# Second norm's deviation chain: its middle on ScalarE in three slots, guess and reciprocal on VectorE

**Profile.** One profiled execution on the slowest core, in us unless ns is written; L12 is line 12 of the kernel. 1 busy time (PEld: TensorE's weight loads), 2 busy tenths in 40 slices (PEclk: granted clock), 3 DMA queues, 4 the chain that ended last, 5 costly groups with the idle time before them and its releaser, 6 DMA issues.

```text
span 853.8 us, 19936 instructions
## 1 busy us (share of the span) xinstructions
PE 774.1 (91%) x7214; PEld 643.2 (75%) x7232; DVE 658.6 (77%) x1514; ACT 439.7 (52%) x921; POOL 485.9 (57%) x598
## 2 busy tenths in 40 slices
PE   6997799999999898778789999999999888999886
PEld 4766678888877676556468888888878788889875
DVE  3542768787878888667989999998888776978874
ACT  3532355565665565556555555555544543544542
POOL 1411566776777666554345666566555676657541
PEclk9999999999999999899889999999999999999988
DMA  8486889688767764336332222222200020011222
GB/s 275 137 250 197 160 125 153 130 135 140 128 112 132 120 96 89 79 85 123 76 79 55 54 54 55 53 55 54 54 2 10 2 71 8 29 56 56 83 83 77
DMA packets 105308, 79.63 MB, mean 93 GB/s; under 512 B 43261, under 2 KB 101967, under 8 KB 104947
## 3 DMA queue, kind: packets, MB, share of 16 engines
q1 hardware_dynamic: 101850, 74.17, 41.5%
q10 hardware_dynamic: 3360, 4.18, 1.5%
HBM read 27.03 MB, written 12.97 MB: 47 GB/s over the span
## 4 chain that ended last, share of the span: by engine, by line
PE 62%; DVE 17%; issue 5%; SPq 2%; ACT 2%; DMA 2%; POOL 1%; ACTq 0%; POOLq 0%; DVEq 0%
PE a_misc L88 13%; PE a_pair L88 11%; PE a_s L1009 7%; PE a_pair L796 4%; PE a_s L772 4%; PE a_pair L814 4%; PE a_pair L970 3%; PE a_s L770 3%; PE a_pair L955 3%; PE a_s L932 2%; PE a_pair L1108 2%; PE a_s L88 2%; DVE c_z L1515 1%; PE a_pair L817 1%; SPq L697 1%
## 5 line engine op out<-in xcount | busy, mean ns | idle before, releaser
L1413 DVE TENSOR_REDUCE a_nm<-a_s 128x2 f32<-128x512 f32 (+1 forms) x192 | 127.2, 678 | 56.3 <-PE a_s L772 55.6
L1924 POOL TENSOR_TENSOR c_hidden<-c_hid,c_hidden 128x256 fp32r<-128x256 f32 x128 | 96.0, 750 | 115.2 <-DVE c_hid L1653 114.8
L1174 ACT ACTIVATE a_pT<-a_pair 128x512 f32<-128x512 f32 x192 | 113.7, 597 | 86.4 <-PE a_pair L796 79.1
L1269 ACT ACTIVATE a_pT<-a_pair 77x512 f32<-77x512 f32 x128 | 76.1, 594 | 141.6 <-PE a_pair L955 137.1
L1009 PE MATMUL a_s<-c_w,c_hidden 128*128 128x256 f32 x768 | 117.4, 292 | 0.0
L88 PE MATMUL a_pair<-c_fxh,c_w 128*128 128x256 f32 x512 | 100.7, 289 | 13.9 <-DVE c_hid L1653 13.9
L1831 POOL TENSOR_SCALAR_AFFINE_SELECT a_pT<-a_pT 128x256 f32<-128x256 f32 (+1 forms) x192 | 91.6, 495 | 33.0 <-ACT a_pT L1174 32.6
L1009 PEld LDWEIGHTS a_s<-c_w,c_hidden 128*128 128x128 f32 x768 | 98.9, 190 | 0.4 <-issue 0.4
L88 PEld LDWEIGHTS a_pair<-c_fxh,c_w 128*128 128x128 f32 x512 | 79.2, 191 | 16.8 <-DVE c_hid L1653 16.7
L796 PE MATMUL a_pair<-a_sq,a_sk 98*128 98x256 bf16 (+1 forms) x512 | 76.6, 254 | 7.1 <-ACT a_pT L1174 7.0
L1653 DVE TENSOR_SCALAR c_hid<-a_pair,ff_b_col 128x256 f32<-128x256 f32 x128 | 61.3, 479 | 25.8 <-ACT c_hidden L1295 25.6
(11 more groups left out here) (258 smaller groups left out, 2143.5 us busy)
## 6 DMA issues: line engine op xcount, KB each, us to landing
a_sq<-a_parts SPq DMA_DIRECT2D x96, 128.0 KB, 4.4
a_sk<-a_parts SPq DMA_DIRECT2D x96, 128.0 KB, 4.6
a_sq<-c_parts SPq DMA_DIRECT2D x96, 128.0 KB
x<-in_xT SPq DMA_DIRECT2D x16, 256.0 KB, 6.1
res<-in_x SPq DMA_DIRECT2D x16, 256.0 KB, 5.6
out<-g_fin SPq DMA_DIRECT2D x16, 256.0 KB, 2.1
a_sk<-kc_parts SPq DMA_DIRECT2D x96, 38.5 KB
fold_rows<-x_fold ACTq DMA_DIRECT2D x1, 2496.0 KB, 9.9
```

The costliest lines, as they stand in the source:

```text
L1174: nc.scalar.activation(pT[g % NPT][:], stps[g % 2][:], ACT.Exp).then_inc(s_exp, 1)
L1269: nc.scalar.activation(pT[g % NPX][0:SC], st_ps[0:SC, :], ACT.Exp).then_inc(c_exp, 1)
L1413: nc.vector.tensor_reduce(nm[c % 2][:, QT * heads[0] + qt:QT * heads[-1] + qt + 1:QT], sps[g % 2][:].rearrange("p (h k) -> p h k", h=len(h ...
L1924: nc.gpsimd.tensor_tensor(hl(m), hid[n % NHID][:], f32(hh(m)), ALU.subtract).then_inc(c_hl, 1)
```

**Timings so far.**

| what | value |
|---|---|
| time, median of 3 runs | 856.72 us (854.1 to 860.8) |
| profiled execution: its time, its span | 855.65 us, 853.8 us |
| granted TensorE clock, mean | 0.967 |
| TensorE busy (matmul) | 774.1 us, 91% |
| VectorE busy | 658.6 us, 77% |
| ScalarE busy | 439.7 us, 52% |
| GpSimd busy | 485.9 us, 57% |
| chain that ended last | TensorE 62%, VectorE 17%, issue 5%, ScalarE 2% |

**Task.**

```python
def layernorm(x, gamma, beta):
    mean = jnp.mean(x, axis=-1, keepdims=True)
    std = jnp.sqrt(jnp.sum((x - mean) ** 2, axis=-1, keepdims=True) / (d - 1))
    return gamma * (x - mean) / (std + EPS) + beta
...
h = layernorm(x + multihead(x, x, x, ..., causal=True), ln1_g, ln1_b)
h = layernorm(h + multihead(h, encoding, encoding, ..., causal=False), ln2_g, ln2_b)
ff = jax.nn.relu(h @ ff_w1.T + ff_b1) @ ff_w2.T + ff_b2
return layernorm(h + ff, ln3_g, ln3_b)
```

**Modification.** For each element VectorE keeps the variance and the first guess of the root (slot 6) and the reciprocal (now slot 2, with the centring behind it). The rest of the chain goes to ScalarE as 12 activations on 128 x 1 or 128 x 2: five in slot 7, five in slot 0, two in slot 1. The ScalarE scaling moves from slot 2 to slot 3, the GpSimd shift from slot 3 to slot 4. Three constants are written once.

```diff
+            def root_next(c):
+                act.wait_ge(c_dev, 2 * (c + 1))
+                nc.scalar.activation(sq2[:], y2[:], ACT.Square, scale=math.sqrt(-ROOT_SLOPE)).then_inc(c_root, 1)
+                act.wait_ge(c_root, 5 * c + 1)
+                for qt in range(QT):
+                    last = nc.scalar.activation(pr2[:, qt:qt + 1], v2[:, qt:qt + 1], ACT.Identity, scale=sq2[:, qt:qt + 1], bias=rootc[:, 0:1])
+                last.then_inc(c_root, 1)
+                act.wait_ge(c_root, 5 * c + 2)
+                for qt in range(QT):
+                    last = nc.scalar.activation(nx2[:, qt:qt + 1], pr2[:, qt:qt + 1], ACT.Copy, scale=y2[:, qt:qt + 1])
+                last.then_inc(c_root, 1)
+
+            def root_last(c):
+                act.wait_ge(c_root, 5 * c + 3)
+                nc.scalar.activation(hf2[:], nx2[:], ACT.Square, scale=math.sqrt(0.5))
+                for qt in range(QT):
+                    last = nc.scalar.activation(ng2[:, qt:qt + 1], v2[:, qt:qt + 1], ACT.Copy, scale=nx2[:, qt:qt + 1])
+                last.then_inc(c_root, 1)
+                act.wait_ge(c_root, 5 * c + 4)
+                for qt in range(QT):
+                    last = nc.scalar.activation(cr2[:, qt:qt + 1], v2[:, qt:qt + 1], ACT.Identity, scale=hf2[:, qt:qt + 1], bias=rootc[:, 1:2])
+                last.then_inc(c_root, 1)
+
+            def root_dev(c):
+                act.wait_ge(c_root, 5 * (c + 1))
+                for qt in range(QT):
+                    last = nc.scalar.activation(dev2[:, qt:qt + 1], ng2[:, qt:qt + 1], ACT.Identity, scale=cr2[:, qt:qt + 1], bias=rootc[:, 2:3])
+                last.then_inc(c_dev2, 1)
...
                 if s == 0:
                     fx_high(n - 5)
+                    root_last(n - 4)
                 if s == 1:
+                    root_dev(n - 4)
                     centred_scale(n + 3, z1, c_zr, c_z, t.rstd)
                     cross_part_one(n + 2)
-                if s == 2:
+                if s == 3:
                     centred_scale(n - 4, z2, c_z2r, c_z2, rstd2)
-                if s == 3:
                     cross_part_two(n + 2)
...
                 if s == 7:
                     cross_shift_high(n)
                     cross_o_high(n - 2)
+                    root_next(n - 3)
...
-            def deviation(c, step):
...
+            def deviation(c):
+                n = QT * c
+                dve.wait_ge(c_agg, QT * (c + 1))
+                nc.vector.tensor_scalar(v2[:], t.mv[:, n:n + QT, 1], D / (D - 1.0), TINY, ALU.mult, ALU.max).then_inc(c_dev, 1)
+                dve.wait_ge(c_dev, 2 * c + 1)
+                nc.vector.tensor_scalar(y2[:].bitcast(I32), v2[:].bitcast(I32), -0.5, ROOT_BITS, ALU.mult, ALU.add).then_inc(c_dev, 1)
+
+            def reciprocal2(c):
+                dve.wait_ge(c_dev2, c + 1)
+                nc.vector.reciprocal(rstd2[:, QT * c:QT * (c + 1)], dev2[:])
...
-                if s == 0:
-                    deviation(n - 4, 2)
+                if s == 2:
+                    reciprocal2(n - 4)
                     centred2(n - 4)
...
-                if s in (6, 7):
-                    deviation(n - 3, s - 6)
+                if s == 6:
+                    deviation(n - 3)
...
-                if s == 3:
+                if s == 4:
                     shifted_rows2(n - 4)
-                if s == 4:
                     cross_part_three(n + 2)
```

More of the change, by code:

```diff
@@ L1 @@
+import math
 from contextlib import ExitStack
@@ L506, in causal_cross_feed_gated @@
     stat, stat2, stat3 = (sb(n, [P, 6], F32) for n in ("stat", "stat2", "stat3"))
-    v2, y2, q2, w2_ = (sb(n, [P, QT], F32)[:] for n in ("var2", "root2", "prod2", "dev2"))
+    v2, y2, sq2, pr2, nx2, hf2, ng2, cr2, dev2 = (sb(n, [P, QT], F32) for n in ("var2", "root2", "square2", "prod2", "next2", "half2", "neg2",
+                                                                                    "corr2", "dev2"))
+    rootc = sb("rootc", [P, 3], F32)
     rstd2 = sb("rstd2", [P, NT], F32)
@@ L584, in causal_cross_feed_gated @@
              "av", "tr", "rc", "on", "nt", "oh", "ol", "y", "res", "stat", "agg", "dev", "z2", "z2r", "h2", "ht2",
-             "kept", "fxh", "fxl", "up", "hh", "hid", "hl", "down", "fres", "fstat", "fagg", "rest_dev", "fdev")
+             "kept", "fxh", "fxl", "up", "hh", "hid", "hl", "down", "fres", "fstat", "fagg", "rest_dev", "fdev", "root", "dev2")
     (c_z, c_zr, c_h, c_ht, c_xh, c_xl, c_q, c_p1, c_r1, c_p2, c_p3, c_s, c_max, c_mt, c_mh, c_ml, c_st, c_exp, c_av, c_tr,
      c_rc, c_on, c_nt, c_oh, c_ol, c_y, c_res, c_stat, c_agg, c_dev, c_z2, c_z2r, c_h2, c_ht2,
-     c_kept, c_fxh, c_fxl, c_up, c_hh, c_hid, c_hl, c_down, c_fres, c_fstat, c_fagg, c_rest_dev, c_fdev) = (sem("c_" + n) for n in names)
+     c_kept, c_fxh, c_fxl, c_up, c_hh, c_hid, c_hl, c_down, c_fres, c_fstat, c_fagg, c_rest_dev, c_fdev, c_root, c_dev2) = (sem("c_" + n) for n in names)
     g_wqg, g_row = sem("g_weights"), sem("g_row")
@@ L1210, in centred_scale @@
                 last.then_inc(done, 1)
+            def root_next(c):
+                if not real(c):
+                    return
+                act.wait_ge(c_dev, 2 * (c + 1))
[9 more added lines that the diff above has]
+            def root_last(c):
+                if not real(c):
+                    return
+                act.wait_ge(c_root, 5 * c + 3)
[8 more added lines that the diff above has]
+            def root_dev(c):
+                if not real(c):
+                    return
+                act.wait_ge(c_root, 5 * (c + 1))
+                for qt in range(QT):
+                    last = nc.scalar.activation(dev2[:, qt:qt + 1], ng2[:, qt:qt + 1], ACT.Identity, scale=cr2[:, qt:qt + 1], bias=rootc[:, 2:3])
+                last.then_inc(c_dev2, 1)
             def cross_x_high(c):
@@ L1475, in next_weight_low @@
                                                ALU.mult, ALU.subtract).then_inc(s_wl, 1)
+            for i, v in enumerate((-ROOT_SHIFT, -1.5, EPS)):
+                nc.vector.memset(rootc[:, i:i + 1], v)
             for v in nm:
```

**Estimate beforehand.** TensorE was taken to bound the steady rounds, VectorE only the edges. Gains of 1, 2 and 2.5 us against 1 us for ScalarE: 856.7 - 5.5 + 1 = 852 us, with 845 to 858 us holding it 8 times in 10.

**After the run.** The kernel needs nearly the same time, 0.32% less.

The kernel after takes 855.88 us (median of 20 runs, 852.44 to 858.44), the kernel before 859.18 us (median of 20 runs, 854.1 to 862.89): ratio 0.9968, 95% interval 0.9954 to 0.9983. That is about 2.7 us less by the ratio, 3.3 us by the two medians. The profiled execution took 857.31 us, with a span of 855.4 us. That is more than the one of before (853.8 us): the profiled execution of before was among its shortest and the one of after among its longer ones, so the two spans are not compared, only stretches of them.

A forecast was written before the change was run, and what follows sets the result against it.

The forecast's parts named there:

- charged 1 us for ScalarE: Twelve ScalarE instructions an element, about 3 us with gaps, mostly hide behind their slots' exponentials and relus; cost 1 us.
- at most 0.25 us: Each of the twelve added ScalarE instructions an element takes no longer than ScalarE's smallest row, 0.25 us.
- The sum of the gains: Time returned in the steady part, before 455 us and after 640 us, together 5.5 us.
- strongest way to the other side: ScalarE chain delays next slot's exponential and relu; TensorE waits about 0.5 us in 16 rounds: 865 us; over 1% slower: 0.06.
- 1 us of TensorE's idle time in the steady part: Over 185 us of steady rounds, freed VectorE time returns 1 us of what TensorE idles.
- Before 455 us: At the early edge, where VectorE sets the pace, 2 us of TensorE's idle time comes back.
- After 640 us: Of TensorE's 10.6 us in 8 waits for VectorE's read of an up tile, 2.5 us comes back.
- the long instruction (883 ns): First of eight small VectorE instructions taken from each element, behind a full-size one; averages 883 ns, counted as saved.

**Why the prediction was wrong in size: ScalarE's part of the chain does not hide.**

The direction was right, the size was not: forecast were 852 us, 4.7 us below a median of 856.7 us of 3 runs; measured are 855.88 us, a ratio of 0.9968, about 2.7 us less. Of the 3.9 us between 852 and 855.88, 2.5 us are the base: the median of the kernel before over 20 runs is 859.18 us.

**The main cause.** Two effects of opposite sign make the result. Taking eight small instructions an element from VectorE is worth 7.2 us: with the new slots, but the twelve ScalarE activations left out (the root's refinement is then left out of the computation), the kernel took 850.29 us, ratio 0.9916 (0.9891 to 0.9941). The twelve activations cost about 4.5 to 5 us: by the two ratios the kernel with them is 4.5 us above the one without, and added to the kernel before, on tiles nobody reads, they made it 862.12 us, ratio 1.0057 (1.0034 to 1.0079). The sum, 4.9 - 7.2 = -2.3 us, agrees with the measured -2.7 us; each of the two terms is known to about 2 us. Moving the centring, the scaling and the shift to later slots gave no gain (ratio 1.0016, 0.9992 to 1.0041).

**The step that failed.** The prediction charged 1 us for ScalarE, because ScalarE is idle almost half of the time; measured are 4.5 to 5 us. The amount of work was foreseen well enough (about 3 us an element with gaps; busy time grew by 2.7 us an element), though its "at most 0.25 us" an activation was too low: those with operands from tiles took 0.29 to 0.38 us. What failed is that most of it would hide. The sum of the gains was too small as well, 5.5 us against 7.2 us, which hid part of the error.

How the load reaches the time is shown in part. (Stretches named by elements are cut at one VectorE instruction that every kernel has once an element, the start of the low part of the second norm's turned rows; the tail runs from the twelfth maximum of the gated stage to the end.) ScalarE runs in program order, and behind the new activations stand the exponential of the next slot and the relu of an up tile, on which VectorE's and then TensorE's next step depends. In the kernel after, from 677.4 to 684.1 us, ScalarE is busy 6.65 of 6.75 us with a run of relu, high part, five activations of the root, two of the gated stage, exponential, relu, high part, five more of the root, exponential. VectorE waits 3.2 us there for a relu, and TensorE 0.84 us for an exponential; otherwise TensorE has work, 5.86 of the 6.75 us. Over elements 9 to 15 the kernel after takes 131.6 us and the one without the twelve activations 125.2 us. From 9 to 13, 82.6 against 76.5 us, TensorE is idle 6.5 against 2.2 us: 1.1 against 0 us for the exponential, 1.4 against 0.9 us for VectorE's read of an up tile, and 4.0 against 1.1 us ahead of the output projection, where the profile names no releaser. With the activations added to the kernel before, TensorE's idle time from element 9 to 15 did not grow (11.6 us, 11.7 us without them). There the stretch from element 13 to 15 took 54.2 us at a granted clock of 0.91, against 50.8 and 52.3 us at 0.97 and 0.93, and the tail 40.2 us at 0.84 against 38.3 and 38.1 us at 0.90. So part of that cost is a lower clock, and it rests on one trace. The prediction named the delayed exponential and relu as its strongest way to the other side, and gave a slowdown of over 1% a chance of 0.06, but put almost nothing of it into the sum.

**Elements 0 to 9: 1 us of TensorE's idle time in the steady part was expected back, none came.** The prediction read that idle time as 1.6 us in 80; by its own row it is 1.44 us. From element 0 to 5 both kernels take the same time (103.65 and 103.51 us), since TensorE is busy over 100 of it; 7.8 us less VectorE and 13.5 us more ScalarE change nothing. From element 5 to 9 the kernel after is 0.8 us longer (86.65 against 85.85 us), which repeated in a second trace of both.

**Before 455 us: 2 us were expected, none came that can be told.** The low part of element 0 starts at 433.81 and 432.68 us in two traces of the kernel before, at 432.55 and 433.66 us in two of the kernel after, and that of element 1 at 452.41 and 451.08 against 451.04 and 452.16 us. With the change made for elements 11 to 15 alone the kernel took 854.29 us, ratio 0.9959 (0.9939 to 0.9979): the whole gain is made late.

**After 640 us: 2.5 us were expected, more came.** From element 9 to 15 the kernel before needs 134.7 and 139.1 us in its two traces, the kernel after 131.6 us in both, 3 to 7.5 us less. Here the gated stage runs beside, and most of what TensorE idles it waits for VectorE (7.3 of 9.3 us from element 9 to 13 of the kernel before). From 640 us on TensorE's wait for VectorE's read of an up tile fell from 10.6 to 4.3 us. Part of it is the clock. In the kernel before TensorE waits 2.8 us for VectorE just before 707 us, and then runs for a while at half the clock, 1.2 instead of 2.4 GHz (stretches of the kernel before around that wait: length, busy of PE, PEld, DVE, ACT, POOL, granted clock, DMA):

```profile
702.00:707.00 5.00, 2.19 (x17) 1.78 (x16) 4.86 (x11) 2.96 (x7) 3.31 (x3) 1.00 0.00 0
...
709.73:712.44 2.71, 2.71 (x14) 2.71 (x14) 1.23 (x4) 0.72 (x4) 2.71 (x3) 0.50 0.23 64
```

In the kernel after the longest such wait is 1.1 us, and the granted clock over elements 13 to 15 is 1.00. In the kernel before it was 0.97 in one trace and 0.93 in the other.

**The tail gives part of it back; the prediction had no term for it.** From the twelfth maximum of the gated stage to the end, the kernel before takes 38.3 and 38.1 us at a granted clock of 0.90, the kernel after 43.7 and 41.7 us at 0.73 and 0.79, with the same matmuls: 3.4 to 5.6 us longer. The kernel without the twelve activations has this too (42.8 us), so the 7.2 us of relief are what is left after it. No instruction of the change is left there. In all three kernels whose last elements have the shorter VectorE chain the tail is 41.5 us or longer, in the three with the whole chain on VectorE 38.1 to 40.2 us. Why the clock stays low for longer there was not settled: the waits ahead of it look alike, and no run changed the tail alone.

**VectorE's saving was itself smaller than counted.** The prediction took the long instruction (883 ns) as one that goes away, and the seven others at 0.16 us: 2.0 us an element, 32 us over 16 elements. Three of the seven in fact took 0.26 to 0.31 us, so that the eight add up to 2.3 us an element; yet busy time fell by 23.5 us, 1.5 us an element. Part of the long time did not belong to the instruction but to its place beside GpSimd, and others inherit it. These are the variance, the integer guess of the root and the centring in the kernel before, 455 to 695 us (busy us, mean ns, idle before):

```profile
L1980 DVE TENSOR_SCALAR a_var<-mv 128x2 f32<-128x2 f32 x11 | 7.4, 670 | 0.1
...
L1982 DVE TENSOR_SCALAR a_root<-a_var 128x2 int32<-128x2 int32 x11 | 5.0, 455 | 0.4
...
L1526 DVE SCALAR_TENSOR_TENSOR c_z<-res,mv,ln_g 128x256 f32<-128x256 f32 x22 | 10.4, 513 | 0.0
```

In the kernel after the guess takes 879 ns and the centring (two an element) 623 ns, while the variance falls to 441 ns: 0.4 us more an element together. Of the chain's 128 x 2 instructions that took over 0.4 us in that stretch, 23 before and 13 after, each ends within 0.06 us of the end of a GpSimd instruction. The timeline of the kernel after shows one case:

```profile
655.35 1.29 POOL L1932 TENSOR_TENSOR res<-res,ff_b 128x512 f32<-128x512 f32 x1
655.45 1.22 DVE L1590 TENSOR_SCALAR a_root<-a_var 128x2 int32<-128x2 int32 x1
```

An operation on 128 x 2 numbers that starts 0.1 us after a GpSimd add ends with it, 1.22 us later. By the Trainium skill, SBUF — State Buffer, section "SBUF: two separate sides", VectorE and GpSimd share a port pair that one instruction holds exclusively for its whole length, on VectorE's side an instruction in a 2-port mode or with two SBUF inputs. The trace agrees with such a wait, 1.22 us against the 0.17 us of the shortest of these instructions; in which mode this one ran no run shows.

**What to carry to other kernels.**

Before work is moved to an engine that is idle half of the time, look at the timeline of the slots that receive it: what stands behind it in program order, and which engine waits for that. Measure both halves apart, the relief alone and the load alone; here they were -7.2 and +4.9 us, and only their difference shows in the result. Look at the granted clock too, also far behind the change. A small instruction that is long in the profile may be long because of its neighbour: take away the instruction and part of the wait can move to the next ones.

**What the runs showed of the hardware that was not expected.**

A ScalarE activation on one or two columns per partition costs by its operands: 187 ns (two columns) with a constant scale, and on one column 288 ns with the scale from a tile, 380 ns with scale and bias from tiles; two of the last kind in a row took 0.67 us together. The Trainium skill, ScalarE: Activation LUTs, section "What ACT_TABLE_LOAD costs", gives 186 ns plus 0.83 ns a column and about 93 ns for each pointer operand, with an overlap of about 93 ns of neighbours; the trace agrees within about 10 ns. Two executions of one kernel can differ in where the TensorE clock is low: the kernel before took 83.97 us from element 9 to 13 at a clock of 1.00 in one trace and 86.75 us at 0.96 in another, while the kernel after, with shorter waits there, repeated to 0.01 us (82.60 and 82.59).
